# Layer 1 of a two-layer kernel: the last stores on another queue, and norm, softmax and addition steps of five units in another order

**Profiler page.** The page is one execution under the profiler, slowest core; times in us unless marked ns, Lnnn a source line. Parts: engine busy times, 40 slices in busy tenths (PEclk is TensorE's granted clock), DMA queues, the critical chain, the costliest instruction groups (busy, mean ns, idle before and its releaser), DMA issues. The chain is left out here.

```text
span 3453.7 us, 38991 instructions
## 1 busy us (share of the span) xinstructions
PE 3326.6 (96%) x10712; PEld 1704.4 (49%) x10712; DVE 2840.9 (82%) x4072; ACT 2414.8 (70%) x4194; POOL 2348.6 (68%) x1567
## 2 busy tenths in 40 slices
PE   5999999999999999999999999998999999999998
PEld 2433343434434343443434344343358877777887
DVE  7899999999999999999999999998853356566532
ACT  3777888888888888888888888886655555432211
POOL 3587999999999999999999999999820011022111
PEclk8999999999999999999999999999999999999999
DMA  9544556565655655555565555555732233366654
GB/s 387 173 102 113 140 152 157 142 170 135 158 142 150 163 149 158 143 156 142 153 168 145 152 144 152 149 136 162 195 84 65 64 104 110 127 212 215 212 183 155
DMA packets 213304, 528.31 MB, mean 153 GB/s; under 512 B 25096, under 2 KB 46280, under 8 KB 207968
## 3 DMA queue, kind: packets, MB, share of 16 engines
q1 hardware_dynamic: 170080, 374.81, 33.5%
q0 software_dynamic: 43008, 151.02, 20.8%
HBM read 344.60 MB, written 80.48 MB: 123 GB/s over the span
## 5 line engine op out<-in xcount | busy, mean ns | idle before, releaser
L656 PE MATMUL p_in<-both_u,win_v 128*128 128x512 f32 (+1 forms) x2208 | 997.4, 599 | 31.2 <-ACT halo L1003 24.7
L683 PE MATMUL p_op<-both_u,rings_f 128*128 128x512 f32 x2016 | 905.1, 599 | 9.5 <-DVE rings_f L1332 9.5
L1248 POOL TENSOR_TENSOR rings_e<-rings_e,rings_f 128x2048 f32<-128x2048 f32 x191 | 866.2, 4535 | 18.8 <-DMA rings_f<-bc_scratch 4.0
L1292 DVE TENSOR_TENSOR_SCAN p_da<-p_da,state,rings_e 128x512 f32<-128x512 f32 x672 | 827.2, 1277 | 42.3 <-issue 29.5
L1317 DVE SCALAR_TENSOR_TENSOR p_cv<-win_v,conv_w,p_cv 128x512 f32<-128x512 f32 x924 | 695.5, 753 | 34.7 <-ACT p_cv L943 14.6
L656 PEld LDWEIGHTS p_in<-both_u,win_v 128*128 128x128 f32 x2208 | 410.9, 191 | 586.8 <-issue 583.4
L683 PEld LDWEIGHTS p_op<-both_u,rings_f 128*128 128x128 f32 x2016 | 375.8, 190 | 526.0 <-issue 507.4
L924 ACT ACTIVATE p_da<-rings_e,A 128x512 f32<-128x512 f32 x768 | 499.5, 682 | 12.6 <-ACT state L929 0.2
L1298 DVE TENSOR_TENSOR rings_e<-p_da,rings_f 128x512 f32<-128x512 f32 x768 | 487.0, 676 | 0.0
L1803 PE MATMUL banks<-x_split,w_split 128*128 128x512 f32 x1152 | 457.6, 397 | 7.1 <-PEq L471 4.2
L1805 PE MATMUL banks<-x_split,w_split 128*128 128x512 f32 x1152 | 450.3, 391 | 0.0
(11 more groups left out here) (291 smaller groups left out, 4316.5 us busy)
## 6 DMA issues: line engine op xcount, KB each, us to landing
rings_e<-rings_e POOLq DMA_DIRECT2D x192, 512.0 KB, 5.4
win_v<-in_win SPq DMA_DIRECT2D x192, 384.0 KB, 3.1
rings_f<-wout_scratch SPq DMA_DIRECT2D x180, 384.0 KB, 4.4
x_ring<-x_scratch SPq DMA_DIRECT2D x186, 256.0 KB, 2.7
q_scratch<-q_ring POOLq DMA_DIRECT2D x96, 256.0 KB, 2.5
x_split<-q_scratch SPq DMA_DIRECT2D x96, 256.0 KB, 3.4
out<-x_ring POOLq DMA_DIRECT2D x96, 256.0 KB, 2.9
rings_f<-in_x SPq DMA_DIRECT2D x84, 256.0 KB, 4.9
```

The source lines that it names most:

```text
L656: last = nc.tensor.matmul(bank_in(i)[:, 0:n], WR[:, i % NW, t, :], XN[:, t, off:off + n], start=(t == 0), stop=(t == XT - 1))
L683: last = nc.tensor.matmul(p_op[:], OR[:, e % NO, k - h * HALF, :], ucol(c * K + k), start=(k == 0), stop=(k == K - 1))
L1248: nc.gpsimd.tensor_tensor(G[:, i % NG], DU[:].unsqueeze(1).broadcast_to([P, NS, N]), BB[:], ALU.mult).then_inc(s_dbu, 1)
L1292: nc.vector.tensor_tensor_scan(bank, bank, G[:, i % NG, n, :], init, ALU.mult, ALU.add)\
```

**Old kernel.**

- median of three runs: 3453.75 us (3452.16 to 3458.75)
- the profiled execution: its time, and its span in the trace: 3455.5 us, 3453.7 us
- PE busy over the span: 3326.6 us, 96%
- DVE, ACT, POOL busy: 82%, 70%, 68%
- start of one large matmul of layer 1 to the next, undisturbed: 0.227 us
- eight logits matmuls of unit 16, and of unit 17: 2.37 us, 1.00 us
- granted clock of TensorE from 2990 to 3020 us: 0.94 of full
- first product of unit 16 begins, by-token logits at its end are done: 3001.27 us, 3042.34 us

**Computes.**

```python
x = x + layer1(_gn(x), W_qkv, W_out, temp)         # _gn: group norm, 32 groups

def layer1(x, W_qkv, W_out, temp):
    x3 = transpose(x).reshape(B, N, C)             # N = 4096 tokens, C = 768
    w = heads(x3 @ W_qkv.T)                        # B, 12, N, 64
    norm = sqrt(sum(w * w, axis=2))                # over the tokens of a batch
    logits = sum((w / max(norm, 1e-12)) ** 2, axis=-1) * temp
    Pi = softmax(logits, axis=1)                   # over the heads
    Pi_n = Pi / (sum(Pi, axis=-1) + 1e-08)
    dots = einsum('bhn,bhnd->bhd', Pi_n, w ** 2)
    out = -(w * Pi[..., None]) / (1.0 + dots)
    return out.reshape(B, N, C) @ W_out.T
```

**Patch.** The six stores of unit 31 leave on SyncE's DMA queue, with semaphores of their own, where before GpSimd issued them. In unit 1 the two small norm matmuls of batch 1 stand at (0, 3) and (1, 1), where both stood at (0, 5). In units 8 and 16 the softmax matmuls stand at the steps of the list FIRST: in unit 8 most of them one or two steps earlier, in unit 16 most of them four or more later. The takes and squared norms of unit 15's tiles 4 and 5 come ahead of the splitting of some input tiles of unit 16, and `selector` ahead of `rest_wo`. The order of VectorE's takes is another in units 8, 9, 16 and 17.

```diff
@@ -1526,6 +1526,7 @@
         s_qs = [sem(f"t_qs{n}") for n in range(NJ)]
         s_rx = [sem(f"t_rx{n}") for n in range(NRX)]
         s_os = [sem(f"t_os{n}") for n in range(NRX)]
+        s_ob = [sem(f"t_ob{n}") for n in range(NRX)]
         s_gv, s_gp, s_ga, s_mv, s_wl, s_xn, s_hi, s_lo = (first[n] for n in "gv gp ga mv wl xn hi lo".split())
         (s_par, s_zero, s_oh, s_ol, s_mm, s_acc, s_ev,
          s_ss, s_n2, s_lsel, s_w2, s_lgp, s_lt, s_tl, s_mx, s_lz, s_ez, s_pi, s_tp, s_pt, s_sum, s_pl, s_pb,
@@ -1606,13 +1607,20 @@
                         return
                     b, k = bk(u)
                     r = XT * (u - UC) + m
-                    if r >= NRX:
+                    if r >= XT * (UC - 1) + NRX:
+                        sp.wait_ge(s_ob[r % NRX], 16)
+                    elif r >= NRX:
                         sp.wait_ge(s_os[r % NRX], 16 * (r // NRX))
                     elif r < NXS:
                         sp.wait_ge(s_ol, XT)
                     else:
                         sp.wait_ge(s_ss, XT * UC)
                     sp.dma_start(RX[:, r % NRX, :], x1_d[b, :, m, k * N:(k + 1) * N]).then_inc(s_rx[r % NRX], 16)
+
+                def store_last(m):
+                    r = XT * (UC - 1) + m
+                    sp.wait_ge(s_ev, XT * (UNITS - 1) + m + 1)
+                    sp.dma_start(OUTR[B - 1, :, m, T - N:T], RX[:, r % NRX, :]).then_inc(s_ob[r % NRX], 16)
 
                 sp.wait_ge(s_zero, 4)
                 sp.dma_start(SB0[0:NH], g["selb_d"]).then_inc(s_par, 16)
@@ -1627,6 +1635,9 @@
                         load_tile(u + 1, q)
                     load_x1(u, 2)
                     load_x1(u, 3)
+                    if u == UNITS - 1:
+                        store_last(0)
+                        store_last(1)
                     if u == UC - 1:
                         for m in range(XT):
                             load_wo(m)
@@ -1636,8 +1647,11 @@
                     load_tile(u + 1, 5)
                     load_x1(u + 1, 0)
                     load_x1(u + 1, 1)
+                for m in range(2, XT):
+                    store_last(m)
                 for n in range(NRX):
-                    sp.wait_ge(s_os[n], 16 * (XT * UC // NRX))
+                    sp.wait_ge(s_os[n], 16 * ((XT * (UC - 1) - n + NRX - 1) // NRX))
+                    sp.wait_ge(s_ob[n], 16 * (2 if (n - 2) % NRX < 2 else 1))
 
             @block.gpsimd
             def _(pool):
@@ -1663,6 +1677,8 @@
                 for u in range(UNITS):
                     store_out(u - 1, 4)
                     store_out(u - 1, 5)
+                    if u == UNITS - 1:
+                        continue
                     cc = soft(u)
                     if cc is None:
                         for m in range(4):
@@ -1684,8 +1700,6 @@
                             store_q(cc, 2 * m + 1)
                             store_out(u, m)
                         store_out(u, 3)
-                store_out(UNITS - 1, 4)
-                store_out(UNITS - 1, 5)
 
             @block.tensor
             def _(pe):
@@ -1730,35 +1744,38 @@
                                                 sh[:, b, CPB:CPB + 1], start=True, stop=True)
                     last.then_inc(s_sp, 1)
 
+                FIRST = {CPB: ((0, 5), (1, 2), (1, 4), (2, 1), (2, 3), (3, 1), (3, 3), (3, 5), (4, 1)),
+                         UC: ((1, 3), (2, 2), (2, 5), (3, 2), (3, 4), (3, 5), (4, 0), (4, 2), (4, 4))}
+
                 def between(u, m, q):
                     cc = soft(u)
-                    if u == 1 and (m, q) == (0, XT - 1):
-                        steps(1)[1](GN_V, GN_P, GN_A)
+                    if u == 1 and (m, q) in ((0, 3), (1, 1)):
+                        first_step = q == 3
+                        pe.wait_ge(s_gv, GN_V + (1 if first_step else 5))
+                        nc.tensor.matmul(p_sm[:, 0:1] if first_step else p_sm[:, 1:2], quad[:],
+                                         gtmp[:, 0:1] if first_step else gtmp[:, 2:3], start=True, stop=True)\
+                          .then_inc(s_gp, 1)
                     if cc is None:
                         return
                     k = cc % CPB
                     at = (m, q)
                     if k == 0:
-                        if at == (0, 5):
+                        place = FIRST[u].index(at) if at in FIRST[u] else None
+                        if place == 0:
                             logits(cc, (0, 1, 2, 3))
-                        if at == (1, 3):
+                        if place == 1:
                             logits(cc, (4, 5))
-                        if at == (1, 5):
+                        if place == 2:
                             logits_by_token(cc)
-                        if at == (2, 2):
+                        if place == 3:
                             pi_by_head(cc)
-                        if at == (2, 5):
+                        if place == 4:
                             broadcast(cc, 0)
                             broadcast(cc, 1)
-                        if at == (3, 1):
-                            broadcast(cc, 2)
-                        if at == (3, 3):
-                            broadcast(cc, 3)
+                        if place in (5, 6, 7, 8):
+                            broadcast(cc, place - 3)
                         if at == (3, 5):
-                            broadcast(cc, 4)
                             logits(cc + 1, (0, 1, 2, 3))
-                        if at == (4, 1):
-                            broadcast(cc, 5)
                         if at == (4, 3):
                             logits(cc + 1, (4, 5))
                         if at == (4, 5):
@@ -1903,8 +1920,9 @@
                             for t in range(4):
                                 square(0, t)
                     elif k == 0:
-                        norm_square(u - 1, 4)
-                        norm_square(u - 1, 5)
+                        if u != UC:
+                            norm_square(u - 1, 4)
+                            norm_square(u - 1, 5)
                         if u == UC:
                             split_wo(4)
                             split_wo(5)
@@ -1968,6 +1986,9 @@
                             for t in range(4):
                                 square(CPB, t)
                         for q in range(XT):
+                            if u == UC - 1 and q == 5:
+                                norm_square(u, 4)
+                                norm_square(u, 5)
                             prepare(nxt, q)
 
             @block.vector
@@ -2095,8 +2116,9 @@
                     cc = soft(u)
                     nxt = u + 1
                     k = u % CPB
-                    take(u - 1, 4)
-                    take(u - 1, 5)
+                    if u != UC and (cc is None or k != 1):
+                        take(u - 1, 4)
+                        take(u - 1, 5)
                     if cc is None:
                         if u == 1:
                             vec.wait_ge(s_gv, GN_V)
@@ -2106,29 +2128,33 @@
                             if q < 4:
                                 take(u, q)
                     elif k == 0:
+                        selector(cc // CPB)
                         if u == UC:
                             rest_wo(4)
                             rest_wo(5)
-                        selector(cc // CPB)
                         rest(nxt, 0)
                         early = is_c(u)
                         if early:
                             take(u, 0)
+                            take(u, 1)
                         less_max(cc)
-                        if early:
-                            take(u, 1)
                         over_sum(cc)
                         rest(nxt, 1)
+                        if early:
+                            take(u, 2)
                         rest_pi(cc)
-                        rest(nxt, 2)
+                        if early:
+                            rest(nxt, 2)
                         weigh(cc, 0)
                         if not early:
                             take(u, 0)
+                            rest(nxt, 2)
                         weigh(cc, 1)
                         if not early:
                             take(u, 1)
                         weigh(cc, 2)
-                        take(u, 2)
+                        if not early:
+                            take(u, 2)
                         weigh(cc, 3)
                         take(u, 3)
                         weigh(cc, 4)
@@ -2171,6 +2199,9 @@
                         if u == UC - 1:
                             rest_wo(3)
                         for q in range(XT):
+                            if u == UC - 1 and q == 3:
+                                take(u, 4)
+                                take(u, 5)
                             rest(nxt, q)
                 take(UNITS - 1, 4)
                 take(UNITS - 1, 5)
```

**Estimate beforehand.** TensorE was taken to bound layer 1, so only waits could be won: 3.6 (unit 16) + 1.3 (unit 8) + 0.9 (unit 1) + 0.6 (end) = 6.4 us, giving 3447.3 us, 8 times in 10 between 3443.0 and 3451.5.

**Outcome.** The kernel needs nearly the same time, 0.35% less.

| | median | lowest to highest |
|---|---|---|
| before, 6 runs | 3453.93 us | 3452.16 to 3458.75 us |
| changed, 6 runs | 3443.14 us | 3440.01 to 3447.7 us |

The ratio is 0.9965, with a 95% interval of 0.9955 to 0.9975: 10.8 us by the medians, faster by 0.35%. The forecast was 3447.3 us, a gain of 6.4 us, with "within 0.2%" as the likeliest class.

The account below looks back on a forecast made before the run.

Parts of the forecast that it names:

- within 0.2%: Whole kernel: the class of a measured time within 0.2% of the old kernel's, given chance 0.51.
- the last term: End of the program: SyncE's queue shortens GpSimd's 0.54 us for the last store, the rest is drain; 0.6 us won.
- the 4.8 us wait before the first logits of the second batch: Unit 16: TensorE's 4.8 us wait goes, as the selector moves ahead of the weight remainders.
- late input tiles: Unit 16: the takes of tiles 4 and 5 delay input tile 5, so the first column ends 1.2 us later.
- a wait for squares of 2.3 us: Unit 16: new TensorE wait before the second logits, their squares standing behind unit 17's first tile on ScalarE; 2.3 us.
- That part of the forecast: Unit 16: the clock penalty, eight logits in 2.37 us against 1.00 in unit 17, should mostly go.
- the 2.1 us wait: Unit 8: TensorE's wait for an emptied bank shrinks as softmax steps come one step earlier; 1.3 us won.
- the wait for the norm: Unit 1: the 0.8 us wait for batch 1's norm goes; 0.9 us won, counting the refill.
- faster by over 0.2%: Whole kernel: the class of a time more than 0.2% below the old kernel's, given chance 0.44.

**Why the prediction was partly wrong.**

**The main cause of the measured gain: GpSimd's closing DRAIN left the end of the program.** At the end of the block that is layer 1, each engine's sequencer runs an instruction called DRAIN; GpSimd's takes 6.7 to 7.6 us. It starts as the last instruction of GpSimd is issued, and the program can't end before it is over. In the old kernel that last instruction was the last store, at 3445.85 us, so the span ended 8.8 us behind the start of the last addition into the residual; with the stores on SyncE's queue it ends 3.15 us behind it. That is 5.7 of the 10.5 us between the two traces: 5.1 us for the DRAIN and 0.6 us for the queue. With the stores alone back on GpSimd the kernel took 3448.48 us where the changed one took 3443.14 (ratios to the old kernel 0.9978 and 0.9965), and the 8.8 us were back. A single memset of one column on GpSimd at that moment, with the six stores on SyncE, cost nearly as much: 3448.69 us (0.9977), and 7.6 us from the last addition to the end. With the first five of the six stores on GpSimd and only the very last on SyncE, the end came 4.7 us behind the last addition, as GpSimd's DRAIN began at 3436.4 us and took 7.56 us.

**The step that failed.** The prediction had the last term as "SyncE's queue shortens this and the rest is drain: 0.6 us". It took the rest of the 8 us behind the last store for an end that stays, whichever engine issues the store, and so put the release of GpSimd's DRAIN at nothing. It measured 5.1 us. The 0.6 us for the queue alone came out as counted: from the start of the last addition to the landing of its store it was 3.43 us on GpSimd's queue and is 2.85 us on SyncE's. The rows to see it were in the trace of before: SyncE had waited for all stores and was at its own DRAIN at 3448.4 us, 5.3 us ahead of the end of the span, so the store was not what the end waited for, and the line of the block names a DRAIN of 7646 ns on GpSimd beside 723 ns on VectorE and 7 ns on SyncE.

**The sizes of the DRAIN and of the queue.** The Trainium skill, in "VectorE: DVE Perf Modes", section "The DRAIN you can't avoid", tells of DRAINs of about 12 ns, constant, on all five engines, before and behind a kernel. SyncE's closing DRAIN of 7 ns is of that order; the one of GpSimd that closes the block here, 6712 to 7646 ns, is not, and the measurement decides. The Trainium skill's "DMA: Bandwidth & Descriptors", section "Specifications", gives a first byte after about 1 us for a DMA that GpSimd issues and 0.6 us for one that SyncE issues; the difference of 0.4 us is an estimate from the page of about what the queue itself is worth. The traces agree in size: the last store of 256 KB landed 2.3 us behind its issue on GpSimd's queue and 2.0 us on SyncE's, and its issue came 0.98 and 0.72 us behind the start of the last addition. The queue itself is a matter of tenths.

**Unit 16: right in its mechanism, its size somewhat off.** The prediction said that the 4.8 us wait before the first logits of the second batch goes, that late input tiles cost 1.2 us, and that a wait for squares of 2.3 us comes, behind a load that waits for the weight remainders; won 3.6 us. The first wait went. The first column of products took 1.4 us longer, near what was said. The wait for squares was over-sized: it was 0.8 us, as TensorE begins with the first of the two squares and the load landed 0.7 us sooner, as the weight remainders did, which the prediction had end no earlier; the four logits behind it then took 1.56 us instead of 1.07. The two traces differ by 2.7 us, and the four traces with the new order (57.3 to 58.1 us for the stretch that holds the unit) differ from the two with the old one (60.9 and 61.9) by 2.8 to 4.6 us, so the 3.6 us of the forecast, 0.9 us above what the pair of traces shows, is within the spread of the runs.

**In unit 16 the earlier selector alone won nothing; TensorE's later places were needed.** With VectorE's and ScalarE's new order kept and only the nine softmax steps of TensorE put back to their old places, the kernel took 3449.41 us (ratio to the old kernel 0.9978, against 0.9965 with the whole change) and the stretch from the small products of unit 15 to the first logits in unit 17 63.7 us, longer than the old kernel's 60.9: the 4.8 us wait turned into one of 3.5 us for the squares and one of 1.5 us for the softmax. ScalarE takes up the tile whose load stands ahead of the squares 22.8 to 24.1 us behind the small products of unit 15 in all seven traces, so here only later places, with products ahead of them, fill the time. The opposite, TensorE's new places with the old order of VectorE and ScalarE, was not run, so how much the later places win alone stays open.

**The clock.** TensorE's granted clock was 0.83 of full from 3010 to 3020 us in the old kernel, behind its 4.8 us of standing: 0.50, that is 1.2 GHz, in each microsecond from 3012 to 3015, and 1.00, 2.4 GHz, from 3016 on. The eight logits that ran there took 2.37 us, the next eight of the same unit 1.07. In the changed kernel, whose single waits in unit 16 are at most 1.1 us, the clock was 1.00 and the first eight took 1.07. That part of the forecast held. The Trainium skill, in "TensorE: Matmul & The Clock Gate", section "Part 1: The HAM clock gate (the "warmup" mystery)", gives 1.2 GHz as TensorE's clock when it is idle. The traces agree: the low stretches in the old kernel, in the one with units 15 and 16 in the old order and in the one with TensorE's old places alone (0.83, 0.74 and 0.85 of full from 3010 to 3020 us) each come in or behind a wait, of 4.8, 4.8 and 3.5 us.

**Units 8 and 1: near what was forecast.** In unit 8 the prediction left 0.8 us of the 2.1 us wait and counted 1.3 us won; the wait was 0.7 us, and the stretch is 1.1 us shorter. In unit 1 it counted 0.9 us; the wait for the norm is gone and the stretch up to unit 8 is 1.0 us shorter. No run put either back alone; these two rest on the comparison of traces. The stretches that hold the rest of layer 1, unit 9 among them, are the same to 0.0 us.

**The class.** 0.2% of the old kernel's time is 6.9 us, just above the 6.4 us that were forecast, so "within 0.2%" had the larger chance. With 5.7 us at the end instead of 0.6, 2.7 us instead of 3.6 in unit 16 and 1.1 instead of 1.3 in unit 8, the sum is 10.5 us, and "faster by over 0.2%" would have been the likeliest case. That the measured 3443.14 us still lies inside the stated range, 3443.0 to 3451.5 us, by 0.14 us, is luck: the 5.1 us of the DRAIN were in no term.

**What to carry to other kernels.**

Look at the last instruction of every engine, and at the line of the block that closes the program, before calling the time behind the last store fixed: an engine with a long closing DRAIN should finish its list early, here by letting SyncE issue the last stores. All of that engine's late work has to move: a single late memset brought back 4.5 us, and the five stores ahead of the last 1.6 us. And when a small matmul waits for a chain of other engines, compare what bounds the next link too: the earlier selector alone was worth nothing, as TensorE then stood before the next link, until its own later order gave it products to do meanwhile.

**What the runs showed of the hardware that was not expected.**

- The DRAIN at the end of the block takes 6.71 to 7.65 us on GpSimd, 4.27 us on TensorE, 0.75 us on ScalarE, 0.72 us on VectorE and 0.007 us on SyncE. On GpSimd it was 7.16 us when its last two stores stood back to back, 7.56 to 7.65 us behind a single store, and 6.71 us behind a memset. What it does in that time was not measured.
- The DRAINs of the other engines are mostly the time of their last work: in the changed kernel VectorE's starts with the last addition (3442.05 us, 0.69 us long) and TensorE's ends at 3442.1 us, where its last matmul ends at 3442.0. GpSimd's is another thing: in the kernel with the memset it goes on for 6.6 us behind an instruction of 0.10 us.
- A short standing of TensorE did not lower its clock in the rows: the waits of 0.8 and 1.1 us in the first column of unit 16 and of 0.8 us in its third left it at 1.00 from 3000 to 3020 us.
- The stretch with the wait of 4.8 us took 60.9 us in the old kernel and 61.9 us with units 15 and 16 in the old order, with the clock at 0.50 in three whole microseconds of the one (3012 to 3015) and in six of the other (3009 to 3015). From the first logits to the second it took 5.85 and 7.01 us. So a price for a wait that moves the clock carries about 1 us of its own spread.
